# Reordering the opening of a fused delta-rule attention and mixture-of-experts kernel

### Which function is being tuned?

```python
# L0_attn: h = layernorm(x)
q, k, v, g = h @ Wq, h @ Wk, h @ Wv, h @ Wg      # 4 heads, dk 128, dv 64
beta = sigmoid(h @ Wb)
k = k * rsqrt(sum(k * k) + 1e-12)
q = q * SCALE
# per step t:  S += k_t (beta_t (v_t - k_t^T S))^T ;  o_t = q_t^T S
o = o * rsqrt(mean(o * o) + EPS) * norm_w * silu(g)
x = x + o @ Wo
# L0_ffn: h = layernorm(x); softmax router, top 2 of 8 experts
x = x + sum_e w_e * (gelu(h @ w1[e].T) @ w2[e].T)
```

### What does the change do?

The first half of the k weight's high part is made ahead of the copy of tile 0's transposed activations, the second half behind it; TensorE's first projection waits for one half at a time. Beta's weight has semaphores of its own, and the beta product of tile 0 moves between the k and the q products. The squares of k, beta's exponential and the q copy of tile 0 come out of the loop into the opening, ahead of layer norm 1 of tile 1 on ScalarE; so do `k_norm`, `q_low` and `k_prime` on VectorE, `k_norm` ahead of the small constants. The v/g weight's parts go ahead of them. GpSimd fills the exponent tile with a memset, and waits for `fc` later. The loads of x tiles 2 and 3 are issued earlier.

```diff
-        half_neg = fc[:, 441:457]
+        half_neg = sb("half_neg", [P, 2 * H])
...
             sp.dma_start(normw_s[:, :], norm_w).then_inc(s_normw_in, 16)
+            load_x(2)
             sp.dma_start(wo_in, wo.rearrange("(k p) n -> p k n", p=P)).then_inc(s_wload[3], 16)
+            load_x(3)
...
         def _(pool):
+            pool.memset(half_neg[:, :], -0.5).then_inc(s_half_neg, 1)
             pool.memset(rowA[:, C:C + 2, :], 0.0).then_inc(s_spare, 1)
-            pool.wait_ge(s_fc, 16)
+            pool.wait_ge(s_half_neg, 1)
...
             ln1(0)
+            weight_hi(0, wk_s[:, 0, 0, :], wk_in[:, 0, :])
+            xnT_evac(0)
+            weight_hi(0, wk_s[:, 0, 1, :], wk_in[:, 1, :])
             act.wait_ge(s_wb, 16)
-            evac(wb_s[:, 0, :, :], wb_in[:, :, :], A_SCALE)
-            weight_hi(0, wk_s[:, 0, :, :], wk_in)
-            xnT_evac(0)
+            evac(wb_s[:, 0, :, :], wb_in[:, :, :], A_SCALE).then_inc(s_wbh, 1)
             weight_hi(1, wq_s[:, 0, :, :], wq_in)
+            weight_hi(2, wvg_s[:, 0, :, :], wvg_in)
+            k_square(0)
+            beta_exp(0)
+            q_evac(0)
             ln1(1)
-            weight_hi(2, wvg_s[:, 0, :, :], wvg_in)
...
                 k_proj(i - 1, 1)
+                if i == 1:
+                    beta_proj(0)
...
                 q_proj(i - 1, 1)
-                beta_proj(i - 1)
+                if i > 1:
+                    beta_proj(i - 1)
...
             ln1_stats(0)
-            weight_lo(0, wk_s, wk_in).then_inc(s_wsl, 1)
+            wk_lo(0)
             xnT_low(0)
-            weight_lo(0, wb_s, wb_in[:, :, :])
+            wk_lo(1)
+            dve.wait_ge(s_wbh, 1)
+            dve.scalar_tensor_tensor(wb_s[:, 1, :, :], wb_in[:, :, :], A_SCALE, wb_s[:, 0, :, :], ALU.mult, ALU.subtract).then_inc(s_wbl, 1)
             ln1_stats(1)
...
             weight_lo(1, wq_s, wq_in).then_inc(s_wsl, 1)
+            weight_lo(2, wvg_s, wvg_in).then_inc(s_wsl, 1)
+            k_norm(0)
             step(dve.tensor_copy(posI[:, :], ident))
...
             dve.sem_inc(s_init, 1)
-            weight_lo(2, wvg_s, wvg_in).then_inc(s_wsl, 1)
+            q_low(0)
+            k_prime(0)
             dve.wait_ge(s_normw, 1)
             weight_lo(3, wo_s, wo_in, normw_s[:, 0:1]).then_inc(s_wsl, 1)
```

More of the change, by code:

```diff
@@ L281, in build @@
         s_wsl = sem("attention_weight_lo")
+        s_half_neg = sem("pool_exponent_ready")
+        s_wbh = sem("beta_weight_hi")
+        s_wbl = sem("beta_weight_lo")
         s_normw = sem("norm_weight_scaled")
@@ L505, in _ @@
             sp.dma_start(normw_s[:, :], norm_w).then_inc(s_normw_in, 16)
+            load_x(2)
             sp.dma_start(wo_in, wo.rearrange("(k p) n -> p k n", p=P)).then_inc(s_wload[3], 16)
+            load_x(3)
             sp.dma_start(mask_s[:, :, :], iconst).then_inc(s_mask, 16)
             init_inverse(0)
-            load_x(2)
             sp.dma_start(router_s[:, :, :], router.rearrange("(k p) n -> p k n", p=P)).then_inc(s_router, 16)
@@ L513, in _ @@
             init_inverse(1)
-            load_x(3)
             init_inverse(2)
@@ L703, in _ @@
             pool.wait_ge(s_spare, 1)
+            pool.wait_ge(s_fc, 16)
             pool.tensor_scalar(rowA[:, C:C + 2, D + 3], rowA[:, C:C + 2, D + 3], lane, float(B * N), ALU.add, ALU.add).then_inc(s_spare, 1)
@@ L977, in next_xnT_evac, with next_k_parts @@
                     xnT_evac(n)
+            def next_k_parts(n):
+                if n > 0:
+                    k_square(n)
+                    beta_exp(n)
+                    q_evac(n)
             act.dma_start(wk_in, wk.rearrange("(k p) n -> p k n", p=P)).then_inc(s_wload[0], 16)
@@ L1011, in _ @@
                 state_hi(i - 5)
-                k_square(i - 2)
-                beta_exp(i - 2)
-                q_evac(i - 2)
+                next_k_parts(i - 2)
                 x_evac(i - 3, 2)
@@ L1200, in k_proj @@
                     done(pe, s_xnTl, n)
-                    if n == 0:
-                        pe.wait_ge(s_wsh, 1)
-                        pe.wait_ge(s_wsl, 1)
+                if n == 0:
+                    pe.wait_ge(s_wsh, k + 1)
+                    pe.wait_ge(s_wsl, k + 1)
                 last = split_mm(p_kv, xnT_of, lambda part, k: wk_s[:, part, k, :], k)
@@ L1218, in beta_proj @@
                     done(pe, s_res, n - 4)
+                if n == 0:
+                    pe.wait_ge(s_wbl, 1)
                 for k in range(KC):
@@ L1231, in q_proj @@
                     if n == 0:
-                        pe.wait_ge(s_wsh, 2)
-                        pe.wait_ge(s_wsl, 2)
+                        pe.wait_ge(s_wsh, 3)
+                        pe.wait_ge(s_wsl, 3)
                 for h in range(2 * a, 2 * a + 2):
@@ L1255, in vg_proj @@
                 if n == 0:
-                    pe.wait_ge(s_wsh, 3)
-                    pe.wait_ge(s_wsl, 3)
+                    pe.wait_ge(s_wsh, 4)
+                    pe.wait_ge(s_wsl, 4)
                 last = split_mm(p_kv, xnT_of, lambda part, k: wvg_s[:, part, k, :], k)
@@ L1427, in wo_make @@
                 if n == 0:
-                    pe.wait_ge(s_wsh, 4)
-                    pe.wait_ge(s_wsl, 4)
+                    pe.wait_ge(s_wsh, 5)
+                    pe.wait_ge(s_wsl, 5)
                 for k in range(KC):
@@ L1886, in weight_lo @@
             def weight_lo(n, parts, src, scale=A_SCALE):
-                dve.wait_ge(s_wsh, n + 1)
+                dve.wait_ge(s_wsh, n + 2)
                 return dve.scalar_tensor_tensor(parts[:, 1, :, :], src, scale, parts[:, 0, :, :], ALU.mult, ALU.subtract)
@@ L2060, in next_xnT_low, with wk_lo @@
                     xnT_low(n)
+            def wk_lo(k):
+                dve.wait_ge(s_wsh, k + 1)
+                dve.scalar_tensor_tensor(wk_s[:, 1, k, :], wk_in[:, k, :], A_SCALE, wk_s[:, 0, k, :], ALU.mult, ALU.subtract).then_inc(s_wsl, 1)
             ln1_stats(0)
-            weight_lo(0, wk_s, wk_in).then_inc(s_wsl, 1)
+            wk_lo(0)
             xnT_low(0)
-            weight_lo(0, wb_s, wb_in[:, :, :])
+            wk_lo(1)
+            dve.wait_ge(s_wbh, 1)
+            dve.scalar_tensor_tensor(wb_s[:, 1, :, :], wb_in[:, :, :], A_SCALE, wb_s[:, 0, :, :], ALU.mult, ALU.subtract).then_inc(s_wbl, 1)
             ln1_stats(1)
@@ L2201, in _ @@
                 second_gate(i - 9)
-                k_norm(i - 3)
+                if i > 3:
+                    k_norm(i - 3)
                 first_gate(i - 9)
                 r_make(i - 4)
-                q_low(i - 3)
+                if i > 3:
+                    q_low(i - 3)
                 y_masked(i - 4, 3)
                 attention_residual(i - 6)
-                k_prime(i - 3)
+                if i > 3:
+                    k_prime(i - 3)
                 ln2_stats(i - 6)
```

### What did one profiled run look like?

One profiled execution on the slowest core, in us unless ns is written; L12 is line 12 of the kernel. 1 busy time (PEld: TensorE's weight loads), 2 busy tenths in 40 slices (PEclk: granted clock), 3 DMA queues, 4 the chain that ended last, 5 costly groups with the idle time before them and its releaser, 6 DMA issues.

```text
span 912.7 us, 29508 instructions
## 1 busy us (share of the span) xinstructions
PE 850.3 (93%) x9870; PEld 669.4 (73%) x9871; DVE 625.5 (69%) x1832; ACT 596.5 (65%) x1645; POOL 439.3 (48%) x430
## 2 busy tenths in 40 slices
PE   3799999999999999999988979999999999999995
PEld 2578887788877888778876657777777777777773
DVE  4678898898988989888885755544455554455552
ACT  3478887888888888888766725444446544444551
POOL 2155554767677676676646543332223222222333
PEclk8999999999999999999997989999999999999998
DMA  6022222333233332332233252322233332223223
GB/s 225 2 71 66 82 65 77 95 95 106 84 95 99 90 107 83 97 99 82 84 107 88 72 118 48 48 48 48 43 48 66 50 50 46 46 46 46 47 36 34
DMA packets 50652, 67.14 MB, mean 74 GB/s; under 512 B 6464, under 2 KB 35008, under 8 KB 50528
## 3 DMA queue, kind: packets, MB, share of 16 engines
q1 hardware_dynamic: 36640, 46.46, 17.5%
q0 software_dynamic: 13344, 17.97, 11.5%
q10 hardware_dynamic: 544, 1.05, 0.3%
HBM read 41.84 MB, written 23.61 MB: 72 GB/s over the span
## 4 chain that ended last, share of the span: by engine, by line
PE 77%; issue 7%; ACT 4%; DVE 4%; POOL 4%; DMA 3%; SPq 0%; DVEq 0%; ACTq 0%; POOLq 0%
PE ps L1158 71%; DMA wst<-w 2%; PE ps L1247 2%; PE ps L1533 2%; ACT inverse_levels L789 1%; PE ps L1190 1%; PE ps L1413 1%; POOL kscale L616 1%; DVE inverse_levels L1815 1%; DMA wb_in<-wb 1%; POOL out L769 1%; POOL w_lo L665 0%; PE ps L1445 0%; ACT kq_wvg L844 0%; ACT Lh L789 0%
## 5 line engine op out<-in xcount | busy, mean ns | idle before, releaser
L789 ACT ACTIVATE inverse_levels<-ps 128x512 f16<-128x512 f32 (+1 forms) x324 | 163.0, 520 | 147.9 <-PE ps L1533 120.6
L769 POOL DMA_INDIRECT out<-inverse_levels,yidx x71 | 119.6, 1684 | 256.2 <-DVE inverse_levels L2273 194.6
L1158 PE MATMUL ps<-inverse_levels,w_hi 128*128 128x256 f16 (+1 forms) x1376 | 192.9, 255 | 1.9 <-issue 1.3
L2236 DVE SCALAR_TENSOR_TENSOR KpAT<-kq_wvg,inverse_levels 128x512 f16<-128x512 f32 (+1 forms) x144 | 98.5, 687 | 111.9 <-ACT inverse_levels L789 109.2
L1158 PE MATMUL ps<-inverse_levels,w_lo 128*128 128x256 f16 (+1 forms) x688 | 164.2, 255 | 0.0
L1158 PE MATMUL ps<-w_s,inverse_levels 128*128 x426 | 141.9, 379 | 6.5 <-issue 3.3
L1158 PEld LDWEIGHTS ps<-inverse_levels,w_hi 128*128 x1376 | 125.4, 98 | 15.7 <-issue 3.2
L1055 ACT ACTIVATE kq_wvg<-ps 128x512 f32<-128x512 f32 (+1 forms) x144 | 85.0, 590 | 67.0 <-PE ps L1158 51.1
L1158 PE MATMUL ps<-w_s,KpAT 128*128 x426 | 116.1, 273 | 1.0 <-issue 1.0
L789 ACT ACTIVATE inverse_levels<-kq_wvg 128x512 f16<-128x512 f32 (+1 forms) x144 | 89.8, 624 | 4.6
L1815 DVE CAST_PREDICATED inverse_levels<-mask_s,ps 128x256 f16<-128x256 int8 x192 | 82.1, 428 | 15.0 <-PE ps L1158 10.0
(11 more groups left out here) (239 smaller groups left out, 1920.7 us busy)
## 6 DMA issues: line engine op xcount, KB each, us to landing
wst<-w SPq DMA_DIRECT2D x58, 256.0 KB, 2.8
inverse_levels<-eye SPq DMA_DIRECT2D x35, 256.0 KB, 5.2
x_s<-x SPq DMA_DIRECT2D x32, 128.0 KB
out<-x_s SPq DMA_DIRECT2D x32, 128.0 KB, 1.7
x_s<-routed_rows SPq DMA_DIRECT2D x7, 260.0 KB
Lh<-routed_rows SPq DMA_DIRECT2D x7, 260.0 KB
Vp<-routed_rows SPq DMA_DIRECT2D x7, 260.0 KB
rowA<-routed_rows SPq DMA_DIRECT2D x7, 260.0 KB
```

Source lines behind the costliest of these rows:

```text
L769: pool.indirect_dma_start(out=out, out_offset=bass.IndirectOffsetOnAxis(ap=yidx[:, q, a:a + 1], axis=0), in_=yrow[:, q % 2, a, :], in_offs ...
L789: return act.activation(dst, src, ACT.Copy, scale=scale)
L1158: return pe.matmul(dst, lhsT, rhs, start=start, stop=stop, **kw)
L2236: dve.scalar_tensor_tensor(hlo[:, q % 2, two, 0:n], hf[:, m, :].rearrange("p (m n) -> p m n", m=2)[:, :, 0:n], H_SCALE, hhi[:, q % 2, two, ...
```

### How fast was the old version?

| what | value |
|---|---|
| time before, median of 3 runs | 909.89 us (906.01 to 910.32) |
| profiled execution: own time / span | 914.49 us / 912.7 us |
| TensorE matmuls busy | 850.3 us (93% of the span) |
| VectorE / ScalarE / GpSimd busy | 625.5 / 596.5 / 439.3 us |
| mean granted TensorE clock | 0.978 |
| first GpSimd power of layer norm 1, tile 0 | starts 5.03 us, after a wait for `fc` |
| first TensorE transposes (wait for the identity's load) | start 6.73 us |
| one k square and its accumulator read | 0.26 + 0.19 us |
| low part of the q or v/g weight on VectorE | 1.21 to 1.23 us |
| tile 0 layer norm statistics ready on VectorE | 4.12 us |
| k scale of tiles 0, 1, 2 starts | 17.92, 32.96, 45.74 us |

### Did it help?

The edit hardly moved the run time (-0.46%).

| | before | after |
|---|---|---|
| median of 7 runs each, us | 909.3 (906.01 to 910.32) | 903.76 (903.41 to 906.54) |
| ratio of after to before, 95% interval | | 0.9954 (0.9939 to 0.9969) |
| profiled execution: own time / span, us | 914.49 / 912.7 | 903.63 / 901.8 |
| first projection of tile 0 on TensorE starts | 9.68 | 8.78 |
| k scale (GpSimd's factors for k) of tile 0 / 1 / 2 starts | 17.92 / 32.96 / 45.74 | 13.22 / 26.55 / 41.02 |

The medians are 5.5 us apart. By the ratio the kernel is 0.46% faster, 4.2 us of 909, and the interval goes from 2.8 to 5.5 us.

What follows compares the result with a forecast made beforehand. The prediction took a chain of short dependent steps of the first tile, not an engine, as the bound. It summed 909.9 - 5.1 (chain) - 0.9 (clock) = 903.9 us and predicted 904.0, between 901.0 and 907.8.

Steps and rivals of the forecast that it cites:

- 5.1 us from a shorter chain: Tile 0's k chain in the opening: three delays removed, so the k transposes start near 15.3 instead of 20.45, 5.1 us.
- That time won in the opening reaches the end: From opening to kernel end: later PE is 93% busy, so time won in the opening should reach the end whole.
- The first projection 1.4 us earlier, near 8.3 us: TensorE, tile 0: with the k weight converted in overlapping halves, the first projection begins near 8.3 instead of 9.68, 1.4 us earlier.
- The k argument near 12.8, the scale right behind it, the transposes near 15.3: Tile 0: after two 1.2 us low parts, k argument near 12.8; k scale starts there, takes 1.66 us; transposes near 15.3.
- GpSimd's own exponent gives nothing more: GpSimd, opening: first scale comes 0.85 us forward, but the identity's load holds the first transposes at 6.7, so no further gain.
- The clock, up to about 3 us, counted as 0.9: TensorE, tile 0: shorter gaps may hold the clock through transposes, v/g products and gram, saving about 3 us; 0.9 counted.
- The chances: Whole kernel's time: faster by over 0.5% 0.67, within 0.5% 0.30, slower 0.03.
- The strongest way to be slower: Tile 1's layer norm, behind tile 0's squares and q copy, starves TensorE; weight pieces run out of step; 912 us.

### Why was the prediction right?

The forecast was 904.0 us, made of 5.1 us from a shorter chain and 0.9 us of clock, 6.0 us in all taken from 909.9; measured were 903.76 us against 909.3. The main mechanism held, and the median fell into the range. That it fell so close is partly luck. By the ratio the gain is 4.2 us, between 2.8 and 5.5, so the sum of 6.0 was too large, and the traces give 4.7 us of lead at tile 2. The points below say which terms held.

**The main cause** is the order of tile 0's k work: squares, beta and the k argument go ahead of tile 1's layer norm on ScalarE and of the constants and the output weight on VectorE. With it the squares start at 11.54 us instead of 14.69, the k argument at 12.77 instead of 17.49, the k scale of tile 0 starts at 13.22 us instead of 17.92, and the k transposes start 4.66 us earlier. With this order alone put back, and all the rest of the change kept (halves, exponent, earlier loads of x), the kernel took 910.16 us, ratio 1.0005 to before. With the order kept, and the halves of the k weight and GpSimd's own exponent put back, it took 904.88 us, ratio 0.9960. How the gain is shared among the moves on ScalarE, VectorE and TensorE isn't shown: only beta's place was taken out by itself, which made tile 0's k scale 1.29 us later and gave 907.16 us, ratio 0.9982 (0.9964 to 1.0000).

**That time won in the opening reaches the end** was right in kind. The lead was 4.72 us at tile 2's k scale, and the medians are 5.5 us apart (4.2 by the ratio). Between tiles 18 and 31 the lead of the two traces shrank from 4.40 to 2.47 us, while the clock fell in neither; the cause stays open. It says little of the change: two other kernels with tile 0's old order were 0.97 and 6.48 us behind the trace of before at tile 31, though their times matched it. So the trace of before was a fast one up to there, and a pause of ScalarE behind it made it slow.

**The first projection 1.4 us earlier, near 8.3 us**, since the k weight comes in halves: it started at 8.78, 0.9 us earlier. The identity's load released the first transposes only at 7.12 us in this trace (6.73 before), and all that follows moved with it. In the trace of the kernel after with only tile 0's beta put back behind its q products, the projection did start at 8.36.

**The k argument near 12.8, the scale right behind it, the transposes near 15.3**: the argument's two steps started at 12.77 and 12.97, the scale at 13.22 and the transposes at 15.79. The two low parts of 1.22 us on VectorE ended at 12.74, and so did beta's exponential, forecast for 12.1: neither alone sets the end. The term of 5.1 us was 4.66. One limit wasn't in the forecast: the scaled k also stands behind the low part of q on VectorE. Where the q products took 2.72 us and not 1.69, in the kernel with halves and exponent put back, that held the transposes back to 17.37 us, with the k scale at 14.26.

**GpSimd's own exponent gives nothing more**: nothing was seen of it by itself. Alone in the kernel before, it brought the first scale from 5.03 to 4.27 us, left the first projection at 9.69 (9.68 before), and gave ratio 0.9995 (0.9979 to 1.0012).

**The clock, up to about 3 us, counted as 0.9** is the step that was treated too simply. The forecast took it as won or not won in tile 0. It was won there: the granted clock stayed at 1.00 where it had been 0.50 to 0.53, and the lead grew from 4.66 us at the k transposes to 6.71 at the gram's first reader. That is 2.0 us and not 3; TensorE also idled for 0.77 us ahead of the gram. Then a stretch at 0.56 to 0.58 from 29 to 33 us, in tile 1, took 1.7 us back. Matmuls added to fill TensorE's gaps there kept the clock at 1.00 and brought tile 2's k scale 1.1 us forward, so that stretch was a cost of the clock and not of a buffer. Falls that follow idle time are seen in the kernel before (1.00 until 16.2 us, 0.52 in the 2 us behind it and 0.50 then, after TensorE's last long work had ended at 14.2) and in the kernel after with tile 0's beta put back behind the q products, where it fell during an idle stretch of 1.52 us. Not every gap costs it: after the change gaps of 1.26 and 0.67 us ahead of the k transposes left it at 1.00. The Trainium skill, "TensorE: Matmul & The Clock Gate", section "What's actually happening", says that the array runs at half of its 2.4 GHz rate when it has been idle and that activity releases it; this case's rows agree, with levels of 0.50 and 1.00, and so do the durations at the start, where TensorE had been idle: the first projection's six matmuls took 2.72 us, and six of the same size, later and at 1.00, took 1.46 us.

What the held clock is worth in the final time stays open. Added matmuls that hold the clock in tile 0 of the old order gave 905.72 us, ratio 0.9967 (0.9952 to 0.9983), and in their one trace tile 2's k scale is 0.67 to 1.63 us earlier than in the three traces of the old order without them. So a part of the gain of the change may come from the clock that its denser opening holds; with beta put back behind the q products, the scale of tile 0 still leads by 3.41 us but the clock is lost, and the time was 907.16 us.

**The chances**: I gave 0.67 to faster by over 0.5%. The medians differ by 0.61%, the ratio is 0.9954, and its interval holds 0.5% within it. So the runs don't settle which of the two it is. A gain of 4.66 us, the chain's term as measured, is 0.51%, at the border itself.

**The strongest way to be slower**, tile 1 starved behind tile 0's squares and q copy, didn't happen: tile 1's transposes on TensorE started at 14.71 us, 1.2 us earlier than before (15.92).

### What carries over to other kernels?

In an opening, follow the first tile's longest chain through every engine's own order: work that is merely in front of it in an in-order stream (another tile's statistics, constants, a weight used later) delays it, and starting the chain earlier can be worth nothing while such work stands in it (here 910.16 us, ratio 1.0005). Where several streams must be reordered, find the step at which they meet (here the k argument) and look at all that stands ahead of it in each stream. Here all were moved together; of the single moves only beta's was tested. Count the gaps of TensorE as well as the chain: two orders with nearly the same chain can differ by the clock that their gaps cost, and a clock won in one tile can be lost in the next.

### What did the runs show of the hardware?

- The second stretch at a lower clock, in tile 1, doesn't seem to follow from a kernel's order alone. Of the eight traces it came after the change, in three of the four with the old order (order put back, own exponent alone, clock held in tile 0) and with beta behind q, and not with the halves put back or with tile 1's gaps filled. The single trace of before had none there: its tile 2 k scale, at 45.74 us, is earlier than that of the same order with GpSimd's own exponent (46.39).
- When TensorE reaches its full rate in the opening differs between traces, and the clock column, which reads 1.00 from the start, doesn't show it. The 24 q products of tile 0 took 1.69 us after the change and 1.84 before, but 2.72 us with the halves put back and, ahead of all added work, in the kernel with tile 1's gaps filled:

```profile
11.56 2.72 PE L1171 MATMUL ps<-inverse_levels,wqk 128*128 128x128 f16 x24
```

- GpSimd's power takes 0.54 to 0.58 us for one column, 1.02 for four and 1.64 for eight, about 0.15 us for each column more. But its first one for tile 1, started at 10.37 us, took 1.65 us for one column after the change, and 1.68 before, while VectorE ran a low part of 1.22 us from 10.39 us on. The rows of that line in the kernel after (minimum, median and maximum in ns):

```profile
L620 POOL TENSOR_TENSOR rs<-mv,half_neg x64: 538/581/1648, 4.5 to 500.3; 128x1 f32<-128x1 f32 x64
L620 POOL TENSOR_TENSOR kscale<-karg,half_neg x32: 1636/1644/1704, 13.2 to 457.9; 128x8 f32<-128x8 f32 x32
L620 POOL TENSOR_TENSOR ors<-oarg,half_neg x32: 1016/1022/1040, 50.0 to 492.9; 128x4 f32<-128x4 f32 x32
```

  The Trainium skill, "GPSIMD Engine Reference", section "Key points", states that GpSimd shares its SBUF interfaces with VectorE and contends with instructions that have two SBUF inputs. The low part is such an instruction, and the trace agrees, with 1.1 us more. The 128x1 multiplication behind it ran beside the next low part and took 0.75 us, where the median of its line is 0.27.
- One execution can hold a pause that no other trace of the case shows (9.53 us of idle ScalarE from 524.6 to 534.1 us). A comparison of two single traces, 10.9 us apart, would have doubled the gain that the medians show.
